# The second gated layer of a macaron transformer block with seven PSUM banks, eight slots and one order over both halves

## The chip, the cores and the metric
The kernel runs on the 8 cores of one Trainium2 chip, each core with its own sequence of 512 tokens and with no traffic between cores. The metric is the device time of one execution in microseconds (us), which is that of the slowest core; lower is better.

## The reference
Each of 8 sequences x (512 x 128, fp32) goes through half a gated feed-forward, an attention block that has a gated layer of its own, and the same half feed-forward again with the same weights:

```python
def _L0_ffn_ref(x, ...):                       # D_IN 128, D_HID 512, ternary weights, a scale per output
    h = silu(_tlin(x, w1_w, w1_s)) * _tlin(x, w2_w, w2_s)
    h = gelu(_tlin(h, h1_w, h1_s))
    h = gelu(_tlin(h, h2_w, h2_s))
    return _tlin(h, w3_w, w3_s)
x = x + 0.5 * _L0_ffn_ref(_layernorm(x), ...)
x = x + _L0_attn_ref(_layernorm(x), ...)       # RMS norms, RoPE, 16 heads, causal softmax, SwiGLU
x = x + 0.5 * _L0_ffn_ref(_layernorm(x), ...)
```

## The kernel before
A core's 512 tokens are two halves j (0 and 1) of 256 tokens. The hidden width of 512 is four chunks c (0 to 3) of 128. Everything is held transposed, hidden unit on the partition, token along the free axis. Each engine's instructions are written out by hand in the order in which it runs them (`@block.tensor`, `@block.scalar`, `@block.vector`, `@block.gpsimd`), and engines wait for each other by semaphores.

**The gated layer.** `f1` is the first feed-forward, `f2` the last layers (the attention's own gated layer "ia", and then the second feed-forward: gated layer "a", hidden layers "h1" and "h2", output "y"). For each unit (j, c) of layer "a" these steps run:
- TensorE makes two products of 128 x 256 in two PSUM banks, called a(j, c) and u(j, c) here: in `f2` by `pe_gated_by_flag` (L314), two matmuls each (L327, L328), whose branch `pe.If` asks whether the weights are exact in the fast format; in `f1` by `pe_gated_whole` (L306).
- ScalarE: silu of a(j, c) into the slot `g` (L335). Here *silu(j, c)*.
- VectorE: u(j, c) times scale times `g` into the slot `hf` (L357). Here *product(j, c)*. It frees the bank of u(j, c).
- ScalarE: `hf` rounded to fp32r into `H` (L341). Here *high(j, c)*.
- GpSimd or VectorE: `hf` minus the rounded part (L380). Here *low(j, c)*. In `f2` chunks 2 and 3 are VectorE's, in `f1` chunk 3 alone.

`g` and `hf` have four slots (`NSLOT`); a unit's silu waits until the low part of the unit four places earlier is written.

**The hidden layer behind it.** `pe_hidden` (L392) makes h1(j, c) of all four chunks of `H`, high and low parts, 8 matmuls of 128 x 256 (L413). For h1(0, 0) TensorE waits first for the bank, then for the low parts of chunks 0 to 2, then takes the branch, and waits for the low part of chunk 3 at that chunk's first matmul.

**Banks.** `last_uses` (L493) gives each PSUM use of `f2` its bank, in TensorE's order. All gated and hidden uses take the next bank of one cycle, 2, 3, 4, 5, 6. `pe_take` (L100) makes TensorE wait until the bank's last user has been read. In layer "a" of half 1 this gives: a(1,2) in bank 5, u(1,2) in 6 behind silu(1,0), a(1,3) in 2 behind product(1,0), u(1,3) in 3, and then h1(0,0) in bank 4, whose last reader is product(1,1). The first feed-forward has a cycle of its own (`first_uses`), banks 0 to 4.

**Flags.** In `f1` VectorE looks for weights that are not exact, TensorE sums what it found, `dve_flag` (L706) writes the flag, and TensorE reads it as a value (`pe_flag_value`) ahead of the last unit of the gated layer. On VectorE the flag of h1 stands behind low(0,3) and product(1,0).

`pe_keep_clock` (L718) issues matmuls of zeros at named places, where TensorE would be idle; there is none between layers "a" and "h1" of `f2`. `place` is the large tile of the softmax, idle in both feed-forwards but for the copy of x and scratch.

## Time and profile before

| | us |
|---|---|
| median of 3 runs (149.23 to 149.40) | 149.24 |
| the profiled execution | 149.17 |
| its slowest core, span from first to last instruction | 147.3 |
| the other cores' spans (0, 2 to 7) | 146.7, 146.7, 145.5, 147.2, 146.9, 146.3, 147.1 |
| TensorE busy, of core 1's span | 129.9 (88%) |
| ScalarE / VectorE / GpSimd busy | 88.4 / 81.5 / 35.6 |

The page is that of core 1, the slowest. The profiled execution is 1.87 us longer than its slowest core's span, and within 0.1 us of the median. Times in the rows are microseconds from the span's start. A row of the timeline that ends in x2 holds two instructions of the kind that follow each other. PE is TensorE, ACT ScalarE, DVE VectorE, POOL GpSimd. PEclk is the granted TensorE clock, 1.00 for 2.4 GHz and 0.50 for 1.2 GHz.

### The profile page before, as it was taken

How to read it: one execution, taken by the hardware profiler on the slowest of the kernel's cores; microseconds unless marked ns; L12 is line 12 of the kernel's file. 1: busy time of each engine (PE TensorE's matmuls, PEld its weight loads, DVE VectorE, ACT ScalarE, POOL GpSimd, SP SyncE). 2: the span in 40 equal slices, each digit the busy share in tenths (PEclk: the TensorE clock that was granted, in tenths of full speed). 3: DMA queues.
4: the chain of work that ended last, by engine and by line, in shares of the span. 5: the costliest groups of instructions: out<-in, count | busy, mean ns of one | idle time of the engine just before them, and what ended most of it. 6: DMA issues, size and time to landing. Idle time of an engine off the chain costs nothing.

```text
span 147.3 us, 3260 instructions; the slowest of 8 cores (145.5 to 147.3 us)
## 1 busy us (share of the span) xinstructions
PE 129.9 (88%) x920; PEld 97.4 (66%) x920; DVE 81.5 (55%) x207; ACT 88.4 (60%) x196; POOL 35.6 (24%) x66
## 2 busy tenths in 40 slices
PE   4696799999888799999999999697699987999992
PEld 1264498899744465567557565445399755999992
DVE  1629567554488479989848911023564767453011
ACT  4034699652466599488728759673352258997520
POOL 6316640000445900013305114230300123300000
PEclk9999999999999999999999999999999999999999
DMA  4767204530100000000000000000000000000002
GB/s 104 173 220 206 85 7 99 117 105 12 64 0 2 0 4 2 0 0 0 2 4 0 0 4 0 0 4 0 2 0 4 0 0 7 0 4 4 4 0 71
DMA packets 2612, 4.84 MB, mean 33 GB/s; under 512 B 672, under 2 KB 1056, under 8 KB 2592
## 3 DMA queue, kind: packets, MB, share of 16 engines
q1 hardware_dynamic: 2448, 4.56, 11.4%
q8 instruction: 13, 0.21, 0.6%
q14 instruction: 7, 0.06, 0.1%
q10 hardware_dynamic: 144, 0.01, 0.1%
HBM read 4.30 MB, written 0.26 MB: 31 GB/s over the span
## 4 chain that ended last, share of the span: by engine, by line
PE 75%; issue 7%; DVE 7%; ACT 6%; DMA 2%; POOL 1%; DVEq 0%; ACTq 0%; POOLq 0%
PE psum L413 19%; PE psum L890 9%; PE psum L447 8%; PE psum L850 7%; PE psum L924 6%; PE psum L311 5%; PE psum L302 4%; PE psum L823 4%; PE psum L852 2%; ACT wide L835 2%; DMA x<-in_x 2%; PE psum L327 2%; PE psum L766 2%; PE psum L722 1%; PE psum L251 1%
## 5 line engine op out<-in xcount | busy, mean ns | idle before, releaser
L413 PE MATMUL psum<-wide,h 128*128 128x256 f32 x256 | 32.0, 285 | 0.8 <-issue 0.5
L413 PEld LDWEIGHTS psum<-wide,h 128*128 128x128 f32 x256 | 31.0, 192 | 1.6 <-issue 1.6
L859 DVE TENSOR_REDUCE neg_max<-psum 128x1 f32<-128x384 f32 (+3 forms) x44 | 25.7, 637 | 4.8 <-PE psum L852 4.3
L901 ACT ACTIVATE place<-psum 128x512 f32<-128x512 f32 x40 | 22.2, 616 | 9.8 <-PE psum L890 9.5
L850 PE MATMUL psum<-wide,qT 128*128 128x512 f32 (+1 forms) x44 | 18.0, 427 | 0.7 <-ACT qT L829 0.4
L912 POOL TENSOR_SCALAR_AFFINE_SELECT place<-place 128x512 f32<-128x512 f32 x16 | 10.0, 635 | 35.6 <-ACT place L901 35.6
L890 PE MATMUL psum<-qT,wide 128*128 128x384 f32 (+2 forms) x64 | 17.9, 356 | 0.5 <-ACT place L901 0.2
L722 PE MATMUL psum<-zero 128*128 128x512 bf16 x44 | 13.0, 421 | 2.0 <-DVE ones L1155 2.0
L183 POOL TENSOR_TENSOR ln_factor<-ln_base,exponent 128x2 f32<-128x2 f32 x8 | 5.6, 694 | 32.2 <-DVE ln_base L163 31.9
L437 ACT ACTIVATE hy<-psum,scales 128x256 f32<-128x256 f32 x16 | 7.6, 476 | 9.2 <-PE psum L413 8.9
L890 PEld LDWEIGHTS psum<-qT,wide 128*128 128x128 f32 x64 | 10.3, 192 | 3.4 <-issue 3.1
L852 PE MATMUL psum<-mask,ident 128*128 128x128 bf16 (+2 forms) x44 | 11.2, 254 | 0.0
L924 PE MATMUL psum<-place,V 128*16 128x256 f32 (+3 forms) x144 | 9.8, 404 | 1.1 <-ACT ctxs L941 1.1
L455 DVE TENSOR_TENSOR x<-x,psum 128x256 f32<-128x256 f32 x6 | 2.5, 421 | 14.3 <-PE psum L447 14.3
L311 PE MATMUL psum<-place,raw_w 128*128 128x256 f32 x32 | 8.0, 388 | 2.5 <-DVE hf L357 2.2
L850 PEld LDWEIGHTS psum<-wide,qT 128*128 128x128 f32 x44 | 8.3, 189 | 2.7 <-issue 2.5
L430 DVE TENSOR_TENSOR wide<-g,wide 128x256 fp32r<-128x256 f32 x16 | 6.7, 424 | 5.9 <-ACT g L424 5.9
L835 ACT ACTIVATE wide<-psum,tables 128x512 fp32r<-128x512 f32 x14 | 8.6, 714 | 1.7 <-PE psum L823 1.7
L335 ACT ACTIVATE g<-psum,scales 128x256 f32<-128x256 f32 x16 | 7.3, 466 | 3.6 <-PE psum L311 2.1
L380 POOL TENSOR_TENSOR wide<-hf,wide 128x256 fp32r<-128x256 f32 x10 | 7.1, 729 | 9.2 <-ACT wide L341 9.2
L357 DVE SCALAR_TENSOR_TENSOR hf<-psum,scales,g 128x256 f32<-128x256 f32 x16 | 7.5, 480 | 2.9 <-ACT g L335 2.2
L852 PEld LDWEIGHTS psum<-mask,ident 128*128 128x128 bf16 x44 | 4.2, 96 | 7.0 <-issue 5.4
(112 smaller groups left out, 206.8 us busy)
## 6 DMA issues: line engine op xcount, KB each, us to landing
raw_h<-in_ffn_h SPq DMA_DIRECT2D x4, 512.0 KB, 5.6
raw_w<-in_ffn_w SPq DMA_DIRECT2D x2, 256.0 KB, 4.0
place<-in_attn_w SPq DMA_DIRECT2D x2, 256.0 KB, 4.0
x<-in_x SPq DMA_DIRECT2D x1, 256.0 KB, 3.0
w<-in_ffn_w SPq DMA_DIRECT2D x1, 256.0 KB, 2.7
wa<-in_attn_qkvo SPq DMA_DIRECT2D x1, 256.0 KB, 3.6
iw<-in_attn_w SPq DMA_DIRECT2D x1, 256.0 KB, 2.6
out_x<-x SPq DMA_DIRECT2D x2, 128.0 KB, 1.7
```

The lines of the kernel that those rows point to most:

```text
L311: pe.matmul(bank, w[:, c * P:(c + 1) * P], self.b.xTw[:, j], start=True, stop=True).then_inc(self.ring.filled, 1)
L413: last = pe.matmul(bank, w[:, k, cols], self.b.H[:, j, src, k, dp], start=(k == 0 and dp == HI), stop=(k == KC - 1 and dp == LO))
L447: last = pe.matmul(bank[:, i * P:(i + 1) * P], self.b.hy[:, j, k, i * P:(i + 1) * P], w[:, k, :], start=(k == 0 and i == 0), stop=(k == KC ...
L722: pe.matmul(psum[:, bank, :], zeros.to_broadcast([P, P]), zeros.to_broadcast([P, S]), start=True, stop=True)
L835: last = act.activation(kz[:, HG * c + r], M.bank(("kT", c)), ACT.Copy, scale=rows[:, r:r + 1])
L850: pe.matmul(heads, qT[:, c, i * P:(i + 1) * P], kz[:, HG * c + r0:HG * c + r0 + n, 0:width], start=True, stop=False)
L852: pe.matmul(heads[:, :, i * P:width], ident16[:, :], mask16[:, :].unsqueeze(1).to_broadcast([P, n, P]), start=False, stop=True).then_inc(X ...
L859: v.tensor_reduce(neg_max[:, c % 2, i, r0:r0 + n], seen, AX_X, ALU.max, negate=True).then_inc(X.read["dve"], 1)
L890: last = pe.matmul(bank[:, col:col + S - j * P if j != 3 else S], kz[:, HG * c + r, j * P:(j + 1) * P], qT[:, c, j * P:S], start=True, sto ...
L901: act.activation(PT[:, c % 2, u], psum[:, score_bank(n), :], ACT.Exp, scale=SCALE).then_inc(exps, 1)
L912: g.affine_select(out=view, in_=view, compare_op=ALU.is_ge, fill=0.0, base=0, pattern=[[0, HG], [1, P]], channel_multiplier=-1).then_inc(m ...
L924: last = pe.matmul(psum[SLOT * r:SLOT * r + NV, bank, first:past], V[:, j, HG * c + r, :], PT[:, c % 2, u, at + first:at + past], start=(j ...
```

## The change
`g` and `hf` lie in `place`, with eight slots each, so that all units of layer "a" have one of their own (in both feed-forwards and in "ia"). In `f2` the uses of layer "a" take banks from a new cycle of seven, `gate_ring`; layers h1 and h2 go on in the old cycle of five, which has now handed out 16 banks rather than 32. `act_gated` runs over both halves at once, in both feed-forwards. In `f2` VectorE has a new order of products and low parts. Line numbers of the functions shift by up to 5.

```diff
 class FfnBuffers:
-    NSLOT = 4
+    NSLOT = 2 * KC
...
-        self.g = sb("g", [P, self.NSLOT, SH], F32)
-        self.hf = sb("hf", [P, self.NSLOT, SH], F32)
+        self.g, self.hf = (t.rearrange("p (n s) -> p n s", s=SH) for t in gate)
...
-    def act_gated(self, act, j, scale, between=None):
-        for c in range(KC + 1):
-            if c < KC:
-                self.act_silu(act, j, c, scale)
-            if between and c in between:
-                between[c]()
-            if c > 0:
-                self.act_gated_hi(act, j, c - 1)
+    def act_gated(self, act, scale, between):
+        units = [(j, c) for j in range(HALVES) for c in range(KC)]
+        for unit, before in zip(units + [None], [None] + units):
+            if unit:
+                self.act_silu(act, *unit, scale)
+            if unit in between:
+                between[unit]()
+            if before:
+                self.act_gated_hi(act, *before)
...
-    uses += gated_uses("a", 0, range(2), ring) + [(("xT", "a", 1), "dve", 7)] + gated_uses("a", 0, range(2, KC), ring)
-    uses += gated_uses("a", 1, range(KC), ring)
+    gate_ring = cycle([2, 3, 4, 5, 6, 1, 0])
+    uses += gated_uses("a", 0, range(2), gate_ring) + [(("xT", "a", 1), "dve", 7)]
+    uses += gated_uses("a", 0, range(2, KC), gate_ring) + gated_uses("a", 1, range(KC), gate_ring)
     for layer in ("h1", "h2"):
         for j in range(HALVES):
             uses += hidden_uses(layer, j, range(KC), ring)
...
+        slots = FfnBuffers.NSLOT * SH
+        gate = [place[:, HID + n * slots:HID + (n + 1) * slots] for n in range(2)]
+        fb = FfnBuffers(sb, H, xTw, gate)
...
-                for j in range(HALVES):
-                    for c in range(KC):
-                        if j > 0 or c > 1:
-                            f2.dve_gated(dve, j, c, scales[:, 1])
-                    f2.dve_gated_lo(dve, j, 2)
-                    f2.dve_gated_lo(dve, j, 3)
+                for j, c in ((0, 2), (0, 3), (1, 0)):
+                    f2.dve_gated(dve, j, c, scales[:, 1])
+                f2.dve_gated_lo(dve, 0, 2)
+                f2.dve_gated(dve, 1, 1, scales[:, 1])
+                f2.dve_gated_lo(dve, 0, 3)
+                for c in (2, 3):
+                    f2.dve_gated(dve, 1, c, scales[:, 1])
+                for c in (2, 3):
+                    f2.dve_gated_lo(dve, 1, c)
```

Banks after the change, by `last_uses`, each with the reader that TensorE waits for: a(1,0) in 3, product(0,0); u(1,0) in 4, silu(0,1); a(1,1) in 5, product(0,1); u(1,1) in 6, silu(0,2); a(1,2) in 1, product(0,2); u(1,2) in 0, silu(0,3); a(1,3) in 2, product(0,3); u(1,3) in 3, silu(1,0). Then h1(0,0) is in bank 3, whose last reader is product(1,3); h1(0,1) in 4, product(1,0); h1(0,2) in 5, silu(1,1); h1(0,3) in 6, product(1,1).

ScalarE in layer "a" of `f2`, before, from silu(0,2) to the table of gelu (L335 is a silu, L341 a high part, L716 the table):

```order
L335 ACTIVATE g<-psum,scales 128x256 [waits last_filled]
L341 ACTIVATE wide<-hf 128x256 [waits last_dve_read]
L335 ACTIVATE g<-psum,scales 128x256 [waits last_filled]
L341 ACTIVATE wide<-hf 128x256 [waits last_dve_read] x2
L335 ACTIVATE g<-psum,scales 128x256 [waits f2_pool_lo_ready,last_filled] x2
L341 ACTIVATE wide<-hf 128x256 [waits last_dve_read]
L335 ACTIVATE g<-psum,scales 128x256 [waits f2_dve_lo_ready,last_filled]
L341 ACTIVATE wide<-hf 128x256 [waits last_dve_read]
L335 ACTIVATE g<-psum,scales 128x256 [waits f2_dve_lo_ready,last_filled]
L716 ACTIVATE warm<-ones 128x1
```

The same place after (L334 is a silu, L340 a high part, L719 the table):

```order
L334 ACTIVATE place<-psum,scales 128x256 [waits last_filled]
L340 ACTIVATE wide<-place 128x256 [waits last_dve_read]
L334 ACTIVATE place<-psum,scales 128x256 [waits last_filled]
L340 ACTIVATE wide<-place 128x256 [waits last_dve_read]
L334 ACTIVATE place<-psum,scales 128x256 [waits last_filled]
L340 ACTIVATE wide<-place 128x256 [waits last_dve_read]
L334 ACTIVATE place<-psum,scales 128x256 [waits last_filled]
L340 ACTIVATE wide<-place 128x256 [waits last_dve_read]
L334 ACTIVATE place<-psum,scales 128x256 [waits last_filled]
L340 ACTIVATE wide<-place 128x256 [waits last_dve_read]
L334 ACTIVATE place<-psum,scales 128x256 [waits last_filled]
L719 ACTIVATE warm<-ones 128x1
```

Silu(1,0) now stands ahead of high(0,3), silus and high parts alternate to the end, and the waits for the low parts are gone. The f1 order moves in the same way.

VectorE in layer "a" of `f2`, behind product(0,1), before (L265 is the low part of x of half 1, L357 a product, L380 a low part):

```order
L265 TENSOR_TENSOR xT<-psum,xT 128x256 [waits f2_xT_hi]
L357 SCALAR_TENSOR_TENSOR hf<-psum,scales,g 128x256 [waits last_act_read,last_filled] x2
L380 TENSOR_TENSOR wide<-hf,wide 128x256 [waits f2_hi_ready] x2
L357 SCALAR_TENSOR_TENSOR hf<-psum,scales,g 128x256 [waits f2_pool_lo_ready,last_act_read,last_filled] x2
L357 SCALAR_TENSOR_TENSOR hf<-psum,scales,g 128x256 [waits f2_dve_lo_ready,last_act_read,last_filled] x2
L380 TENSOR_TENSOR wide<-hf,wide 128x256 [waits f2_hi_ready] x2
```

The same place after:

```order
L264 TENSOR_TENSOR xT<-psum,xT 128x256 [waits f2_xT_hi]
L357 SCALAR_TENSOR_TENSOR place<-psum,scales,place 128x256 [waits last_act_read,last_filled] x3
L380 TENSOR_TENSOR wide<-place,wide 128x256 [waits f2_hi_ready]
L357 SCALAR_TENSOR_TENSOR place<-psum,scales,place 128x256 [waits last_act_read,last_filled]
L380 TENSOR_TENSOR wide<-place,wide 128x256 [waits f2_hi_ready]
L357 SCALAR_TENSOR_TENSOR place<-psum,scales,place 128x256 [waits last_act_read,last_filled] x2
L380 TENSOR_TENSOR wide<-place,wide 128x256 [waits f2_hi_ready] x2
```

Product(1,0) moves ahead of low(0,2), and product(1,1) ahead of low(0,3); in both, product(1,3) is the last product and low(1,2) and low(1,3) follow it.

## Rows read from the trace of the kernel before
**Rows 1.** Spans and granted clock of two late cores.
```profile
core 1: 147.3 us, clock 1.000
...
core 4: 147.2 us, clock 0.988
```

**Rows 2.** Chain of waits, core 1, from 108 us on: start, length, what.
```profile
123.19 0.47 ACT g L335
...
125.16 0.34 issue
125.50 15.62 PE psum L413 x128
141.12 3.59 PE psum L447 x32
```

**Rows 3.** Timeline, core 1: start, length, engine, line; idle and releaser in brackets.
```profile
120.85 0.42 DVE L265 TENSOR_TENSOR xT<-psum,xT 128x256 fp32r<-128x256 f32 x1
...
120.97 0.47 ACT L335 ACTIVATE g<-psum,scales 128x256 f32<-128x256 f32 x1
...
121.35 0.41 ACT L341 ACTIVATE wide<-hf 128x256 fp32r<-128x256 f32 x1
...
121.65 0.47 ACT L335 ACTIVATE g<-psum,scales 128x256 f32<-128x256 f32 x1
...
121.79 0.35 PE L327 MATMUL psum<-xT,w 128*128 128x256 f32 x1 [0.16 <-issue]
...
122.20 0.42 ACT L341 ACTIVATE wide<-hf 128x256 fp32r<-128x256 f32 x1
...
122.29 0.48 DVE L357 SCALAR_TENSOR_TENSOR hf<-psum,scales,g 128x256 f32<-128x256 f32 x1 [0.18 <-PE psum L328]
...
122.34 0.36 PE L327 MATMUL psum<-xT,w 128*128 128x256 f32 x1
...
122.97 0.36 PE L327 MATMUL psum<-xT,w 128*128 128x256 f32 x1
...
123.79 0.35 PE L327 MATMUL psum<-xT,w 128*128 128x256 f32 x1 [0.35 <-ACT g L335]
123.82 0.88 DVE L357 SCALAR_TENSOR_TENSOR hf<-psum,scales,g 128x256 f32<-128x256 f32 x2
...
124.45 0.36 PE L327 MATMUL psum<-xT,w 128*128 128x256 f32 x1 [0.18 <-DVE hf L357]
...
124.96 1.42 POOL L380 TENSOR_TENSOR wide<-hf,wide 128x256 fp32r<-128x256 f32 x2 [2.33 <-ACT wide L341]
...
125.50 3.26 PE L413 MATMUL psum<-wide,h 128*128 128x256 f32 x25 [0.34 <-issue]
...
126.02 0.48 DVE L357 SCALAR_TENSOR_TENSOR hf<-psum,scales,g 128x256 f32<-128x256 f32 x1 [0.19 <-ACT g L335]
...
127.77 0.76 DVE L380 TENSOR_TENSOR wide<-hf,wide 128x256 fp32r<-128x256 f32 x2 [1.27 <-ACT wide L341]
```

**Rows 4.** Timeline of the first gated layer, core 1.
```profile
14.44 1.41 POOL L380 TENSOR_TENSOR wide<-hf,wide 128x256 fp32r<-128x256 f32 x2
14.45 0.81 ACT L341 ACTIVATE wide<-hf 128x256 fp32r<-128x256 f32 x2 [0.74 <-DVE hf L357]
...
15.36 0.77 DVE L380 TENSOR_TENSOR wide<-hf,wide 128x256 fp32r<-128x256 f32 x1 [0.61 <-ACT wide L341]
...
16.45 0.14 DVE L708 TENSOR_SCALAR flag<-psum 1x1 int32<-1x1 f32 x1
...
17.49 1.10 PE L311 MATMUL psum<-place,raw_w 128*128 128x256 f32 x4 [1.02 <-DVE hf L357]
```

**Rows 5.** Core 4 by stretch: length; busy us of PE to POOL; PEclk; DMA.
```profile
9.00:12.00 3.00, 3.00 (x9) 2.36 (x9) 1.90 (x3) 0.84 (x2) 1.04 (x1) 0.50 0.79 258
...
12.50:14.00 1.50, 1.50 (x9) 1.32 (x8) 1.50 (x3) 1.08 (x3) 1.45 (x2) 1.00 0.89 221
```

**Rows 6.** Timeline of TensorE, core 4, ahead of that stretch.
```profile
7.40 0.41 PE L251 MATMUL psum<-ident,xn 128*128 128x128 f32 x2 [1.51 <-DVE xn L192]
```

More of the change, by code:

```diff
@@ L200, with __init__ @@
 class FfnBuffers:
-    NSLOT = 4
-    def __init__(self, sb, H, xTw):
+    NSLOT = 2 * KC
+    def __init__(self, sb, H, xTw, gate):
         self.xn = sb("xn", [P, HALVES, NTH, D], F32)
         self.xT, self.xTw = sb("xT", [P, HALVES, 2, SH], F32R), xTw
-        self.g = sb("g", [P, self.NSLOT, SH], F32)
-        self.hf = sb("hf", [P, self.NSLOT, SH], F32)
+        self.g, self.hf = (t.rearrange("p (n s) -> p n s", s=SH) for t in gate)
         self.t = sb("squares", [P, HALVES, NTH, D], F32)
@@ L609, in build @@
         xTw = place[:, NU * S + 2 * HID:NU * S + 2 * HID + HALVES * SH].rearrange("p (j s) -> p j s", j=HALVES)
-        fb = FfnBuffers(sb, H, xTw)
+        slots = FfnBuffers.NSLOT * SH
+        gate = [place[:, HID + n * slots:HID + (n + 1) * slots] for n in range(2)]
+        fb = FfnBuffers(sb, H, xTw, gate)
         A = Ring(sem, psum, "first", first_uses())
@@ L1093, in _ @@
                 act.wait_ge(loaded["scales"], 16)
-                f1.act_gated(act, 0, scales[:, 0])
-                f1.act_gated(act, 1, scales[:, 0], {KC - 1: lambda: act_table(act, ACT.Gelu)})
+                f1.act_gated(act, scales[:, 0], {(1, KC - 1): lambda: act_table(act, ACT.Gelu)})
                 act_low_halves(act, "h2b")
@@ L1141, in _ @@
                 f2.act_xT(act, "a", 0, None)
-                f2.act_gated(act, 0, scales[:, 0], {1: lambda: f2.act_xT(act, "a", 1, None)})
-                f2.act_gated(act, 1, scales[:, 0], {KC - 1: lambda: act_table(act, ACT.Gelu)})
+                f2.act_gated(act, scales[:, 0], {(0, 1): lambda: f2.act_xT(act, "a", 1, None),
+                                                 (1, KC - 1): lambda: act_table(act, ACT.Gelu)})
                 for j in range(HALVES):
```

## The prediction
> **What bounds the kernel now.** I read the chain of waits first. Near the end it holds one long piece without a stop: 128 matmuls of the hidden layers h1 and h2 from 125.50 to 141.12, and the output's 32 behind them to 144.7 [rows 2]. Every microsecond by which h1(0,0) starts earlier or later is a microsecond at the end, as long as TensorE then runs through. Ahead of that piece the chain leaves TensorE, for ScalarE's silu at 123.19 [rows 2]. The timeline shows why [rows 3]: TensorE starts a unit of the gated layer at 121.79, 122.34 and 122.97, stops for u(1,2) until silu(1,0) has been read (123.79), and again for a(1,3) until product(1,0) has (124.45). These two stops are what the change is about. The layer's last matmuls end at about 125.16, h1(0,0) starts 0.34 later, with nothing to wait for but the branch [rows 2].
>
> **Second gated layer, TensorE.** With seven banks each use of half 1 goes behind something read long before: u(1,2) behind silu(0,3), read at 122.12 (121.65 + 0.47), a(1,3) behind product(0,3), at 122.77 (122.29 + 0.48) [rows 3]. Both stops go. Units follow each other by 0.55 to 0.63 (121.79, 122.34, 122.97), so the last unit starts at about 123.6 instead of 124.45, and TensorE is done with the layer at 124.3 instead of 125.16: 0.85 earlier. With 0.34 behind it, h1(0,0) could start at 124.64, and the change would bring 0.86.
>
> **What is late next.** But the old cycle of five goes on where it stood after 16 uses, and gives h1(0,0) bank 3, that of u(1,3). So TensorE now waits, ahead of the branch, for product(1,3), the last of the eight. Before, it waited for product(1,1), over at 124.70 (123.82 + 0.88), and product(1,3), 126.02 to 126.50, was in nobody's way [rows 3]. When is it over in the new order? Steps from [rows 3]: after a silu the next instruction of ScalarE starts 0.38 later (120.97, 121.35), after a high part 0.30 later (121.35, 121.65). A product starts 0.16 after its silu's end (123.66, 123.82), a second one 0.40 to 0.44 behind it, and a high part 0.10 after its product's end.
> - high(0,2) at 122.20 as before; silu(1,0) 122.51 to 122.98; high(0,3) 122.89 to 123.31; silu(1,1) 123.20 to 123.67.
> - product(1,0) 123.14 to 123.62; low(0,2) behind it to 124.0; product(1,1) 123.95 to 124.43.
> - high(1,0) 123.72; silu(1,2) 124.03 to 124.50; high(1,1) waits for product(1,1), 124.53; silu(1,3) 124.84 to 125.31.
> - low(0,3) on VectorE from 124.4 meets GpSimd's low(1,0) from 124.24, 0.71 long (1.42 for two), and may last to 125.2; product(1,2) then ends by 125.6, in time.
> - product(1,3) starts at 125.5, after silu(1,3), and ends at 126.0.
>
> It is half a microsecond earlier than before, but it now stands in TensorE's way. From its end to the first matmul I take 0.52, the lag of the one wait of this kind in the rows: VectorE's xT over at 121.27, the branch behind the wait, first matmul at 121.79 [rows 3]. The lower bound is 0.15, from a product's end to a matmul without a branch (124.30, 124.45). So h1(0,0) starts at 126.5, bounds 126.1 and 126.7 (product(1,3) at 126.2 if each step costs a tenth more): **+1.0 us** against 125.50, bounds +0.6 and +1.2. The 0.86 won is lost again, and 1.0 more.
>
> **Behind h1(0,0)** nothing new is late. h1(1,0) comes 32 matmuls later, at 130.4, and wants low(1,2) and low(1,3), which were over at 128.53 [rows 3] and come half a microsecond earlier with the table of gelu, whose load follows silu(1,3). The gelu slots wait for parts eight units back, long written. So the lateness reaches the end undiminished.
>
> **The clock.** TensorE would have nothing from 124.3 to 126.5, 2.2 us, where its longest break in this half was 0.35 before [rows 3], and no matmuls of zeros are placed there. On core 4, TensorE was idle for 1.51 us ahead of 7.40, did little between, and the granted clock then fell: 0.50 from 9 to 12, back at 1.00 in the stretch from 12.5 [rows 5, 6]. That cost nothing there, as the first layer waited for others anyway; core 4 ended with the rest [rows 1]. Here the same fall would come on h1, where TensorE is the chain. A stretch of 3 to 4 us at 1.2 GHz makes half of its matmuls late: 1.5 to 2.0 us, less up to 0.5 where it begins inside the wait, and less again since a matmul's cost isn't all clock. I take **+1.4**, bounds 1.0 and 2.0. No row has these matmuls at the low clock; it is nearest to the lower bound, since the stretch will partly fall in the wait. Whether it comes hangs on where the wait lies when the chip looks at a core's activity. That differs between cores, and the slowest of eight counts: by the table's spans all cores but one are within 1.0 of core 1, so one of those seven is enough.
>
> **First gated layer.** Its banks stay. ScalarE now has silu(1,0) ahead of high(0,3), so that high(0,3) ends some 0.28 later than at 15.26, and VectorE's low(0,3) starts at 15.64 instead of 15.36. Behind low(0,3) come product(1,0), the flag at 16.45 and, 0.9 after the flag's end, TensorE's last unit at 17.49 [rows 4]: this is on the path. But low(0,3) took 0.77 where two of its kind take 0.76 [rows 3]: GpSimd's low parts lasted to 15.85, and it ended 0.28 after that, at 16.13. Started at 15.64 it would be over at 16.06 if alone. I take that GpSimd's end still decides: 16.13, **0**. The upper bound is 0.28 (0.77 again from the later start), the lower 0, since product(0,3) and all ahead of it stay. The Trainium skill, SBUF — State Buffer, section "SBUF: two separate sides", says that VectorE with two SBUF inputs and GpSimd take a shared port pair exclusively, for a whole instruction, and that the loser fully blocks. By it the later start costs nothing; if the two shared the ports instead, the cost would be between nothing and 0.28. The lag of 0.28 after GpSimd's end speaks for the rule.
>
> Slots and place: eight slots take away waits that cost nothing (the low parts were ready before the silus), and the same bytes in another tile cost nothing. Layer "ia" keeps its banks, and a(0,0) of layer "a" goes behind the last product of "ia", which the output "iy" had needed already: 0.
>
> **The sum.** 149.17 of the profiled execution (0.07 under the median) + 0 + 1.0 + 1.4 = **151.6 us**.
>
> **Rivals.**
> 1. The same wait without a fall of the clock on a late core: 149.17 + 1.0 = 150.2 (149.8 to 150.4). For it: granted clock 1.000 on core 1 throughout [rows 1], whose breaks were shorter. Against: eight cores, and the break is longer than the one ahead of core 4's fall.
> 2. Faster: h1(0,0) follows TensorE's own last matmul, at 124.64, 149.17 - 0.86 = 148.3. It needs product(1,3) over by 124.1, before silu(1,3) can begin. It decides from there on: each tenth later costs a tenth. Only if the wait is for another reader than I read out of the banks does this come.
> 3. Gain and loss balance: product(1,3) over at 125.0, so 149.2. ScalarE's alternation would have to run a microsecond faster than its rows.
> 4. Slower by the first layer too: 0.28 on top of any of these.
>
> **How the numbers follow.** Forecast (wait and clock) 0.68, rival 1 0.24, rival 2 0.05, rival 3 0.03. Rival 4 only widens. The range takes in both slower cases with their bounds: 149.17 + 0.6 = 149.8 at the low end; at the high end 1.2 + 2.0 would give 152.4, but both extremes at once are unlikely, and I stop at 152.2. About 0.2% (0.3 us) is what a measurement of this kernel can tell from no change: faster 0.06, within 0.03, slower 0.91.
>
> **What would show it.** On TensorE an idle piece of some 2 us ahead of the first L413 of the second half of the program, with product(1,3) as its releaser and no idle ahead of u(1,2) and a(1,3). Product(1,3) near 126.0. PEclk at 0.50 for some 3 us around 126 to 131 on most cores, and matmuls of L413 at up to twice their spacing there. In the first layer, low(0,3) later but the flag where it was. The prediction is wrong if h1(0,0) starts before 125.5, if the last product isn't its releaser, or if the clock stays at 1.00 on the slowest cores.

## The result, and the profile after

| | before | after |
|---|---|---|
| median (4 runs each) | 149.32 us (149.23 to 149.72) | 151.50 us (151.28 to 152.21) |
| ratio after / before, 95% interval | | 1.0157 (1.0132 to 1.0182) |
| the profiled execution | 149.17 | 152.21 |
| span of its slowest core | 147.3 (core 1) | 150.7 (core 7) |

The kernel became 2.2 us slower; the forecast was 151.6. The page after is that of core 7. Its lines on TensorE and on the clock: busy time, share and count, and then the clock in 40 slices of 3.77 us.

```profile
PE 132.6 (88%) x920; PEld 100.0 (66%) x920; DVE 81.0 (54%) x207; ACT 88.9 (59%) x196; POOL 35.9 (24%) x66
...
PEclk9999999999999999999999999999999996599999
```

TensorE ran 920 instructions before too; what is new are the two slices at 6 and 5. They lie at 124 to 132 us, at the start of h1, as forecast. Span and mean clock of three cores (those of before are in [rows 1]):

```profile
core 1: 146.5 us, clock 1.000
...
core 4: 148.5 us, clock 1.000
...
core 7: 150.7 us, clock 0.977
```

The other five cores have 0.988 or 0.989. In the three runs timed beside the profiled one, five, seven and eight of the eight cores have 0.988 or 0.989; the eighth core of the second has 0.977.

Chain of waits of core 7 from layer "a" on (start, length, what), which answers to [rows 2]:

```profile
124.49 0.98 POOLq L1019
125.47 0.72 issue
126.19 18.28 PE psum L413 x128
144.47 3.59 PE psum L447 x32
...
148.15 0.42 DVE x L455
```

The same 128 matmuls took 15.62 in [rows 2] and take 18.28 here, and 0.72 of TensorE's own time stands ahead of them. Timeline of core 7 (start, length, engine, line; idle time before and its releaser in brackets), which answers to [rows 4], then a place in the attention (L893 is a matmul of the scores, L904 the exponential behind it), then what answers to [rows 3]:

```profile
14.19 1.41 POOL L380 TENSOR_TENSOR wide<-place,wide 128x256 fp32r<-128x256 f32 x2
...
15.38 0.50 DVE L380 TENSOR_TENSOR wide<-place,wide 128x256 fp32r<-128x256 f32 x1 [0.89 <-ACT wide L340]
...
16.20 0.14 DVE L711 TENSOR_SCALAR flag<-psum 1x1 int32<-1x1 f32 x1
...
17.24 1.10 PE L310 MATMUL psum<-place,raw_w 128*128 128x256 f32 x4 [1.02 <-DVE place L357]
...
70.70 0.47 PE L893 MATMUL psum<-qT,wide 128*128 128x512 f32 x1
...
71.27 1.18 ACT L904 ACTIVATE place<-psum 128x512 f32<-128x512 f32 x2 [0.18 <-PE psum L893]
...
120.35 0.42 DVE L264 TENSOR_TENSOR xT<-psum,xT 128x256 fp32r<-128x256 f32 x1
...
121.28 0.36 PE L326 MATMUL psum<-xT,w 128*128 128x256 f32 x1 [0.17 <-issue]
...
121.84 0.35 PE L326 MATMUL psum<-xT,w 128*128 128x256 f32 x1
...
122.47 0.36 PE L326 MATMUL psum<-xT,w 128*128 128x256 f32 x1
...
123.02 0.33 PE L326 MATMUL psum<-xT,w 128*128 128x256 f32 x1
...
123.41 0.28 PE L327 MATMUL psum<-xT,w 128*128 128x256 f32 x1
...
123.78 0.41 DVE L380 TENSOR_TENSOR wide<-place,wide 128x256 fp32r<-128x256 f32 x1
123.79 1.67 POOL L380 TENSOR_TENSOR wide<-place,wide 128x256 fp32r<-128x256 f32 x2 [1.66 <-ACT wide L340]
...
124.28 0.46 ACT L334 ACTIVATE place<-psum,scales 128x256 f32<-128x256 f32 x1
...
124.91 0.48 DVE L357 SCALAR_TENSOR_TENSOR place<-psum,scales,place 128x256 f32<-128x256 f32 x1 [0.24 <-ACT place L334]
...
126.19 6.13 PE L413 MATMUL psum<-wide,h 128*128 128x256 f32 x27 [2.50 <-POOL wide L380]
```

In layer "a" everything is to be read from one instruction, VectorE's low part of x of half 1 (L265 before, at 120.85 in [rows 3]; L264 here, at 120.35), since cores and runs start at different times. Called *xT of half 1* from here on. The four units of half 1 follow each other without a stop: 121.28, 121.84, 122.47, 123.02. TensorE is done at 123.69 and then idle for 2.50. Silu(1,3) ends at 124.74, product(1,3) at 125.39, and h1(0,0) starts 0.80 later. The trace names GpSimd as releaser, whose low parts ended at 125.46. The product is the other candidate, and experiments 1 and 3 decide between them.

The stretches of 2 us on core 7: length, busy us (and instructions) of PE, PEld, DVE, ACT, POOL, then the granted clock, the DMA share and GB/s.

```profile
124.00:126.00 2.00, 0.00 (x0) 0.00 (x0) 1.15 (x3) 1.98 (x4) 1.46 (x2) 0.87 0.00 0
126.00:128.00 2.00, 1.81 (x8) 1.81 (x9) 0.76 (x2) 0.85 (x4) 0.00 (x0) 0.50 0.00 0
128.00:130.00 2.00, 2.00 (x12) 2.00 (x11) 0.43 (x1) 0.84 (x2) 0.00 (x0) 0.50 0.00 0
130.00:132.00 2.00, 2.00 (x11) 2.00 (x11) 0.43 (x1) 1.07 (x3) 0.00 (x0) 0.50 0.03 8
132.00:134.00 2.00, 2.00 (x18) 2.00 (x18) 0.43 (x2) 1.45 (x4) 0.00 (x0) 0.93 0.00 0
```

The same on core 4, which had the same idle piece and no fall:

```profile
126.00:128.00 2.00, 1.32 (x11) 1.32 (x12) 0.76 (x2) 1.35 (x5) 0.00 (x0) 1.00 0.00 0
128.00:130.00 2.00, 2.00 (x19) 2.00 (x18) 0.53 (x2) 1.76 (x5) 0.00 (x0) 1.00 0.03 8
```

At 2.4 GHz 19 matmuls of h1 fit in 2 us, at 1.2 GHz 11 or 12. TensorE is busy for all of the 2 us in both; only the count tells them apart.

**Where the time went.** The table has four distances, read on all eight cores of each profiled execution. They leave out the start: f1's h1(0,0) comes at 16.6 to 18.5 us before and at 16.8 to 18.7 after, by core.

| distance, us | before | after |
|---|---|---|
| first layer: VectorE's last reduction for the flag of h1, to the flag | 3.58 to 3.70 | 3.62 to 3.70 |
| middle: f1's h1(0,0) to xT of half 1 | 102.35 to 102.40 | 102.07 to 102.13 |
| xT of half 1 to f2's h1(0,0) | 4.65 | 5.84 |
| f2's h1(0,0) to the last addition | 19.30 | 19.30 (2 cores), 20.78 to 20.81 (5 cores), 21.96 (core 7) |

The forecast's base with the differences of the usual core is 149.17 - 0.27 + 1.19 + 1.50 = 151.59; the median is 151.50. Core 7 had 2.66 in place of 1.50, which is why the profiled execution, at 152.21, is the slowest of the four.

**When h1(0,0) starts.** In the kernel before, the reader of its bank, product(1,1), ends at 124.70 and h1(0,0) starts at 125.50 (both in [rows 3]): 0.80, the lag found above behind product(1,3). It is 0.80 (0.797 to 0.799) on all eight cores of before. So h1(0,0) hung on its bank before the change too, although TensorE's last matmul was only 0.34 back and the trace calls that piece "issue". The experiments below bear this out with other readers.

### The profile page after: what moved, and what is told of

Same layout as the page of the kernel before. It is cut to its first block, busy times and chain, and to the rows that moved or that the text cites. A ratio compares the mean times of both kernels' runs of the same rounds, so it can differ in the third digit from the quotient of the medians.

```text
span 150.7 us, 3240 instructions; the slowest of 8 cores (146.5 to 150.7 us)
## 1 busy us (share of the span) xinstructions
PE 132.6 (88%) x920; PEld 100.0 (66%) x920; DVE 81.0 (54%) x207; ACT 88.9 (59%) x196; POOL 35.9 (24%) x66
## 4 chain that ended last, share of the span: by engine, by line
PE 73%; ACT 9%; issue 6%; DVE 5%; DMA 2%; POOL 1%; POOLq 1%; DVEq 0%; ACTq 0%
PE psum L413 20%; PE psum L893 9%; PE psum L447 7%; PE psum L853 7%; PE psum L927 6%; PE psum L301 4%; PE psum L310 4%; PE psum L826 4%; PE psum L855 2%; DMA x<-in_x 2%; ACT wide L838 2%; PE psum L769 2%; PE psum L725 1%; PE psum L250 1%; ACT place L424 1%
## 5 line engine op out<-in xcount | busy, mean ns | idle before, releaser
L413 PE MATMUL psum<-wide,h 128*128 128x256 f32 x256 | 34.6, 299 | 3.0 <-POOL wide L380 2.5
L413 PEld LDWEIGHTS psum<-wide,h 128*128 128x128 f32 x256 | 33.6, 207 | 3.8 <-issue 3.8
L904 ACT ACTIVATE place<-psum 128x512 f32<-128x512 f32 x40 | 22.2, 616 | 9.5 <-PE psum L893 9.3
L893 PE MATMUL psum<-qT,wide 128*128 128x384 f32 (+2 forms) x64 | 17.9, 356 | 0.3
L725 PE MATMUL psum<-zero 128*128 128x512 bf16 x44 | 13.5, 434 | 2.0 <-DVE ones L1157 2.0
L893 PEld LDWEIGHTS psum<-qT,wide 128*128 128x128 f32 x64 | 10.3, 192 | 3.1 <-issue 2.8
L430 DVE TENSOR_TENSOR wide<-place,wide 128x256 fp32r<-128x256 f32 x16 | 6.7, 424 | 10.4 <-ACT place L424 10.4
L422 ACT ACTIVATE wide<-psum,scales 128x256 fp32r<-128x256 f32 x16 | 7.7, 483 | 4.8 <-PE psum L413 4.3
L334 ACT ACTIVATE place<-psum,scales 128x256 f32<-128x256 f32 x16 | 7.5, 466 | 3.6 <-PE psum L310 2.1
L380 POOL TENSOR_TENSOR wide<-place,wide 128x256 fp32r<-128x256 f32 x10 | 7.4, 755 | 8.5 <-ACT wide L340 8.5
L357 DVE SCALAR_TENSOR_TENSOR place<-psum,scales,place 128x256 f32<-128x256 f32 x16 | 7.6, 479 | 2.7 <-ACT place L334 1.7
```

Source lines behind the costliest of these rows:

```text
L413: last = pe.matmul(bank, w[:, k, cols], self.b.H[:, j, src, k, dp], start=(k == 0 and dp == HI), stop=(k == KC - 1 and dp == LO))
L725: pe.matmul(psum[:, bank, :], zeros.to_broadcast([P, P]), zeros.to_broadcast([P, S]), start=True, stop=True)
L893: last = pe.matmul(bank[:, col:col + S - j * P if j != 3 else S], kz[:, HG * c + r, j * P:(j + 1) * P], qT[:, c, j * P:S], start=True, sto ...
L904: act.activation(PT[:, c % 2, u], psum[:, score_bank(n), :], ACT.Exp, scale=SCALE).then_inc(exps, 1)
```

## The experiments

The theory: h1(0,0) stands in the bank of u(1,3), waits there for product(1,3), and the idle piece costs a fall of the clock besides. Rivals were that GpSimd's low parts hold h1(0,0), that the slots or the new order cost something, and that the fall is not what makes the 1.5. The kernel before was timed on the chips of these runs at 149.47 (experiments 1, 2, 3, 6), 149.06 (4, 5, 7, 8) and 149.58 (9 to 11). An edit is against the changed kernel where nothing else is said.

**1. The hidden layers' cycle moved by one.** h1(0,0) goes to bank 4, last read by product(1,0). All later uses of the cycle move by one with it; nothing else changes.

```diff
     uses += gated_uses("a", 0, range(2, KC), gate_ring) + gated_uses("a", 1, range(KC), gate_ring)
+    for _ in range(1):
+        next(ring)
     for layer in ("h1", "h2"):
```

> The changed kernel, but the hidden layers' cycle of five skips one bank, so that h1(0,0) lies in bank 4 behind product(1,0) and no longer in bank 3 behind product(1,3); nothing else differs. Theory (the bank of h1(0,0) makes TensorE wait for the last product): the idle piece of 2.5 us ahead of h1(0,0) goes, h1(0,0) starts 3.7 to 3.9 us after the start of VectorE's low part of x of half 1 (5.84 in the changed kernel, 4.65 before), the granted clock stays at 1.00 behind it, and the time is 148.1 to 148.5 us. Rival (the releaser that the trace names, GpSimd's low(1,1), or the new order itself makes the start late): the distance stays at 5.8, the clock falls as in the changed kernel, and the time stays near 151.5.

Measured: 147.98 us, 0.9895 (0.9854 to 0.9936) of before. Timeline of core 1:

```profile
122.68 0.48 DVE L357 SCALAR_TENSOR_TENSOR place<-psum,scales,place 128x256 f32<-128x256 f32 x1 [0.38 <-PE psum L327]
...
123.44 0.28 PE L327 MATMUL psum<-xT,w 128*128 128x256 f32 x1
...
123.82 1.71 POOL L380 TENSOR_TENSOR wide<-place,wide 128x256 fp32r<-128x256 f32 x2 [1.66 <-ACT wide L340]
123.96 2.29 PE L413 MATMUL psum<-wide,h 128*128 128x256 f32 x17 [0.24 <-issue]
...
124.93 0.48 DVE L357 SCALAR_TENSOR_TENSOR place<-psum,scales,place 128x256 f32<-128x256 f32 x1 [0.24 <-ACT place L334]
```

TensorE goes on 0.24 after its own last matmul, 1.57 before GpSimd's low parts are over (125.53) and 1.45 before product(1,3) is. So GpSimd's parts, which are the same here, do not hold h1(0,0). Product(1,0), the new reader of its bank, ends at 123.16, and h1(0,0) starts 0.80 later, on all eight cores: it hangs on its bank here as well, and not on the last matmul. From xT of half 1 to h1(0,0) it is 3.58 instead of 5.84, and all eight cores have 19.30 behind it. Against this version one bank number is the whole loss: 2.26 of wait and 1.5 of clock, 3.76 together; the medians differ by 3.5 (151.50 and 147.98), and by 4.0 in experiments 10 and 11, side by side.

**2. Matmuls of zeros in the idle piece.** They keep TensorE busy and leave the wait as it is.

```diff
-              "cT 0": 1, "wo 0": 2, "wo": 3, "xT ia": 4, "xT a": 4}
+              "cT 0": 1, "wo 0": 2, "wo": 3, "xT ia": 4, "xT a": 4, "h1": 8}
...
                 f2.pe_gated_by_flag(pe, "a", 1, (w1, w2), (raw_w1, raw_w2), inexact_w)
+                pe_keep_clock(pe, "h1")
```

> The changed kernel with eight matmuls of zeros on TensorE between the gated layer and h1(0,0), some 1.7 us; the wait for product(1,3) stays. Theory (the fall of the clock is a cost of its own, 1.5 us on a core that has it, and comes from the idle piece): h1(0,0) starts where it did, 5.8 us after the low part of x of half 1, the granted clock stays at 1.00, 128 matmuls and the output take 19.3 us from h1(0,0)'s start to the last addition on every core, and the time is 150.0 to 150.3. Rival (the clock falls for another reason, such as the heat or load of all cores together): core clocks of 0.989 and 20.8 us stay, time 151.5 or more.

Measured: 149.95 us, 1.0031 (1.0017 to 1.0046) of before. Timeline of core 7 (L725 are the zeros):

```profile
123.85 1.92 PE L725 MATMUL psum<-zero 128*128 128x512 bf16 x8
...
125.21 0.48 DVE L357 SCALAR_TENSOR_TENSOR place<-psum,scales,place 128x256 f32<-128x256 f32 x1 [0.24 <-ACT place L334]
...
126.50 1.69 PE L413 MATMUL psum<-wide,h 128*128 128x256 f32 x12 [0.74 <-POOL wide L380]
```

The product still ends 0.81 ahead of h1(0,0), xT of half 1 is still 5.85 ahead of it, and the tail is 19.30 on all eight cores. The fall of the clock by itself is 1.50 by the distances (20.8 to 19.30). The medians give 1.55 (151.50 to 149.95), but were not timed side by side; experiments 9 and 11 were, and give 151.74 - 149.56 - 0.39 of lag = 1.79. What remains over before is 149.17 - 0.27 + 1.19 = 150.09 by the table, and 149.95 was measured; against the kernel before on the same chip, 149.47, it is 0.48 where the table gives 0.92.

**3. The kernel before, with only h1(0,0) put in the last unit's bank.** The opposite of 1: five banks, four slots, the old order. The cycle skips four, and h1(0,0) falls in bank 3.

```diff
     uses += gated_uses("a", 1, range(KC), ring)
+    for _ in range(4):
+        next(ring)
     for layer in ("h1", "h2"):
```

> The kernel before, with its own order, four slots and five banks, but with the hidden layers' cycle moved by four, so that h1(0,0) lies in the bank of u(1,3). Theory (the bank alone costs): TensorE waits for product(1,3), which ends 5.65 us after the start of the low part of x of half 1, and starts 0.5 to 0.8 later, at 6.2 to 6.5 instead of 4.65; the idle piece of about 2 us makes the clock fall on some cores: 150.9 to 151.1 without a fall, 152.4 to 152.6 with it. Rival (the lateness comes from the new order of silus and products, the bank hardly matters): 149.3.

Measured: 153.41 us, 1.0261 (1.0235 to 1.0287) of before. Timeline of core 2:

```profile
126.83 0.48 DVE L357 SCALAR_TENSOR_TENSOR hf<-psum,scales,g 128x256 f32<-128x256 f32 x1 [0.18 <-ACT g L335]
...
128.12 6.14 PE L413 MATMUL psum<-wide,h 128*128 128x256 f32 x37 [2.14 <-DVE hf L357]
```

The collision alone, without any other part of the change, makes the kernel slower. The lag is again 0.80 to 0.81, and here the trace names the product. From xT of half 1 it is 6.46, 1.81 more than before; six cores have 20.60 to 20.79 behind h1(0,0), two 19.30. The sum, 149.17 + 1.81 + 1.47 = 152.45, is 1.0 under what was measured: in each run two or more cores had a mean clock of 0.977, more time at 1.2 GHz than 0.989. In the profiled execution those are cores 2 and 5, and the trace shows where the second stretch lay: at 8.5 to 12.0 us on core 2 and at 8.0 to 11.4 on core 5, in the first gated layer, and the tail has but one (20.74 and 20.79). Core 2 was late at f1's h1(0,0) as well, at 19.30, 0.83 behind core 1 of before; core 5 wasn't (18.47), so the early stretch alone does not make a core late. With 0.83, 1.81 and 1.44 the profiled execution is explained (153.22 against 149.17). Where the second stretch lay in the timed runs isn't known.

**4. Banks alone.** The kernel before with the cycle of seven for layer "a", and the hidden cycle moved so that h1(0,0) doesn't collide.

```diff
-    uses += gated_uses("a", 0, range(2), ring) + [(("xT", "a", 1), "dve", 7)] + gated_uses("a", 0, range(2, KC), ring)
-    uses += gated_uses("a", 1, range(KC), ring)
+    gate_ring = cycle([2, 3, 4, 5, 6, 1, 0])
+    uses += gated_uses("a", 0, range(2), gate_ring) + [(("xT", "a", 1), "dve", 7)]
+    uses += gated_uses("a", 0, range(2, KC), gate_ring) + gated_uses("a", 1, range(KC), gate_ring)
+    for _ in range(1):
+        next(ring)
```

> The kernel before with the seven banks for the second gated layer and nothing else of the change, and the hidden layers' cycle skips one bank, so that h1(0,0) is in bank 4 behind product(1,0). Theory (without the new order VectorE reaches product(1,0) at 3.0 to 3.5 us after its low part of x, and the lag from a product to h1(0,0) is 0.8 as in the runs so far): TensorE's two stops go, and h1(0,0) starts at 4.2 to 4.3 us (4.65 before; 3.58 with banks, slots and order together): 149.0 to 149.1 us. Rival (banks alone do the whole): 3.6 and 148.4.

Measured: 148.67 us, 0.9980 (0.9957 to 1.0003). h1(0,0) comes 0.40 earlier (4.25), on every core; the middle stays at 102.38. The interval takes in no change at all. TensorE's last matmul of the layer ends 0.90 earlier (3.41 in place of 4.31), but h1(0,0) gets only 0.40 of it, since product(1,0) ends at 3.45 in the old order, and it starts 0.80 behind that.

**5. Slots alone.** The kernel before with eight slots in `place`.

```diff
 class FfnBuffers:
-    NSLOT = 4
+    NSLOT = 2 * KC
...
-        self.g = sb("g", [P, self.NSLOT, SH], F32)
-        self.hf = sb("hf", [P, self.NSLOT, SH], F32)
+        self.g, self.hf = (t.rearrange("p (n s) -> p n s", s=SH) for t in gate)
```

> The kernel before with the eight slots in the softmax's tile and nothing else of the change. In all kernels with the change's slots and order, the stretch from h1(0,0) of the first feed-forward to the low part of x of half 1 in the second takes 102.1 us, in those without 102.4. Theory (the slots bring this, through ScalarE's four slot waits of the first layer, which are four instructions fewer): 102.1 here, 4.65 from there to h1(0,0) as before, time 149.0 to 149.1. Rival (the new order of silus in the first layer brings it): 102.4 and 149.3.

Measured: 148.72 us, 0.9969 (0.9947 to 0.9991). 4.65 from xT of half 1 to h1(0,0), as before, and low(0,3) of f1 takes 0.65 to 0.78 as before. But the middle is 102.10 to 102.16: here the 0.27 is already.

**6. Slots and order, old banks.** The changed kernel with the five-bank cycle of before all the way; h1(0,0) is in bank 4 behind product(1,1).

```diff
-    gate_ring = cycle([2, 3, 4, 5, 6, 1, 0])
-    uses += gated_uses("a", 0, range(2), gate_ring) + [(("xT", "a", 1), "dve", 7)]
-    uses += gated_uses("a", 0, range(2, KC), gate_ring) + gated_uses("a", 1, range(KC), gate_ring)
+    uses += gated_uses("a", 0, range(2), ring) + [(("xT", "a", 1), "dve", 7)] + gated_uses("a", 0, range(2, KC), ring)
+    uses += gated_uses("a", 1, range(KC), ring)
```

> The changed kernel with the old cycle of five banks for the second gated layer: eight slots and the new order stay, h1(0,0) is in bank 4 behind product(1,1) as before the change. Theory (the order alone takes away most of TensorE's two stops, since silu(1,0) and product(1,0) come 0.7 earlier, and the seven banks are what brought the collision): h1(0,0) 4.1 to 4.3 us after the low part of x of half 1 (4.65 before), clock 1.00, time 148.6 to 149.0. Rival (without seven banks the order gains nothing): 4.65 and 149.0 to 149.3.

Measured: 148.47 us, 0.9931 (0.9906 to 0.9956). Timeline of core 5:

```profile
123.81 0.48 DVE L357 SCALAR_TENSOR_TENSOR place<-psum,scales,place 128x256 f32<-128x256 f32 x1
...
125.09 3.13 PE L413 MATMUL psum<-wide,h 128*128 128x256 f32 x24 [0.67 <-DVE place L357]
```

Product(1,1) ends at 124.29, h1(0,0) starts 0.80 later: the same lag behind another product of the same kind. It is 4.31 from xT of half 1, 0.34 less than before. The middle is 102.07 to 102.14 on seven cores and 102.48 on core 5, where TensorE stood 0.38 longer once, at 29.2 us in f1's hidden layers. So order and slots gain; the banks as the change deals them out lose.

**7. Where the 0.27 in the middle comes from.** Experiment 1 with four waits on a semaphore that was fulfilled long before, ahead of f1's gelus on ScalarE. They replace in number the waits of f1 that the slots had made superfluous, and change no order and no data.

```diff
                 act_low_halves(act, "h2b")
+                for _ in range(WAITS):
+                    act.wait_ge(dve_consts, 1)
                 for j in range(HALVES):
```

> The kernel of e1_hidden_banks_moved with four more waits on ScalarE ahead of the gelus of the first feed-forward, on a semaphore that is long there, so that ScalarE's program has as many instructions as before the change from there on. Theory (the 0.27 us in the attention hang on where ScalarE's instructions lie in its program, not on slots or order): the stretch takes 102.4 again, time 148.2 to 148.4. Rival (slots, their place or the order bring it): 102.1 and 148.0.

Measured: 147.95 us, 0.9924 (0.9903 to 0.9945), on a chip where before is 149.06. The middle is 102.33 to 102.41 on all cores: the 0.27 is gone. On core 1 of this run and of experiment 1, the engines' instructions lie within 0.06 us of each other from f1's h1(0,0) up to the place shown next, so no delay of the four waits themselves is carried there. The place where it goes and comes, first in the kernel before (timeline of core 1):

```profile
70.95 0.47 PE L890 MATMUL psum<-qT,wide 128*128 128x512 f32 x1
...
71.79 1.09 ACT L901 ACTIVATE place<-psum 128x512 f32<-128x512 f32 x2 [0.46 <-PE psum L890]
```

and here, core 1 too:

```profile
70.88 0.47 PE L896 MATMUL psum<-qT,wide 128*128 128x512 f32 x1
...
71.73 1.09 ACT L907 ACTIVATE place<-psum 128x512 f32<-128x512 f32 x2 [0.46 <-PE psum L896]
```

From the matmul's end to the exponential it is 0.37 and 0.38 in these two, and 0.10 in the changed kernel (70.70 + 0.47 to 71.27, above). The four instructions stand 50 us ahead of that place. So what changed is not what ScalarE does there, but where its instructions lie in its program. The lag has moved rather than gone: of two neighbouring pairs of exponentials, the first has 0.38 and the second 0.10 in before and in experiments 3, 4 and 7, whose programs have such waits, and the first 0.10 and the second 0.38 in all others, on every core. Only at the first pair does it hold TensorE. The traces also record an 8 KB instruction transfer (queue 14) that begins 0.6 to 1.0 behind the end of the long lag each time: 53.95 to 54.32 after f1's h1(0,0) in those four, and 55.26 to 55.96 in the others. That this transfer has to do with the lag is not shown: no experiment moved it by itself.

Product(1,0) ends 0.05 later here than in experiment 1 (2.84 and 2.79 from xT of half 1), and h1(0,0) starts 0.06 later, though TensorE's last matmul ends where it did: once more 0.80 behind the reader.

**8. The lag of 0.80: without the branch.** From here on experiment 2 is the base, which keeps the clock out. h1(0,0) takes no branch on the flag; the path for weights that are not exact is left out for that chunk.

```diff
+            if (self.ring.uses[0][0], layer, j, c) == (("xT", "ia", 0), "h1", 0, 0):
+                for k in range(KC):
+                    if k == KC - 1:
+                        self.lo_of((before, j, k)).wait(pe, (before, j, k))
+                    for dp in (HI, LO):
+                        last = pe.matmul(bank, w[:, k, cols], self.b.H[:, j, src, k, dp],
+                                         start=(k == 0 and dp == HI), stop=(k == KC - 1 and dp == LO))
+                last.then_inc(self.ring.filled, 1)
+                continue
             with pe.If(inexact != 0):
```

> The kernel of e2_zeros_in_the_wait, with the wait for product(1,3) and the eight matmuls of zeros, but h1(0,0) alone is computed without the branch on the flag (the path for weights that are not exact is left out for this one chunk). Theory (the 0.8 us from the last product's end to the first matmul are the branch behind the wait): the lag falls to 0.15 to 0.3, h1(0,0) starts 5.2 to 5.35 us after the low part of x of half 1 instead of 5.85, time 149.3 to 149.5. Rival (the lag is the wake-up of TensorE after a wait of this length, whatever follows): 0.8 and 149.95.

Measured: 149.59 us, 1.0038 (1.0018 to 1.0058), on a chip where before is 149.06. Timeline of core 6 (L405 are h1(0,0)'s matmuls):

```profile
125.24 0.48 DVE L357 SCALAR_TENSOR_TENSOR place<-psum,scales,place 128x256 f32<-128x256 f32 x1 [0.24 <-ACT place L334]
...
126.27 1.19 PE L405 MATMUL psum<-wide,h 128*128 128x256 f32 x8 [0.48 <-POOL wide L380]
```

The lag is 0.55, so the branch is 0.25 of the 0.80, where the expectation had it make nearly all of it. Something else is left: [rows 3] has 0.15 from a product's end to a matmul without a branch.

**9. The lag: the wait for the bank put last.** In the changed kernel TensorE waits for the bank first, and then passes three waits for low parts that were fulfilled long before.

```diff
         for c in chunks:
-            bank = self.ring.pe_take(pe, (layer, j, c), SH)
             cols = slice(c * P, (c + 1) * P)
             if c == 0:
                 for k in range(KC - 1):
                     self.lo_of((before, j, k)).wait(pe, (before, j, k))
+            bank = self.ring.pe_take(pe, (layer, j, c), SH)
             with pe.If(inexact != 0):
```

> The kernel of e2_zeros_in_the_wait, but h1(j,0) waits for the low parts of chunks 0 to 2 first and for its bank last; so nothing but the branch stands between the wait for product(1,3) and the first matmul. Without the branch the lag was still 0.55. Theory (the rest of the lag are the three waits behind the bank's, each some 0.1 though long fulfilled): from the last product's end to h1(0,0) 0.5 to 0.55 instead of 0.80, as for the wait behind the low part of x (0.52), and 5.55 to 5.6 us from that low part's start; time 0.25 under e2, 149.2 to 149.7 by chip. Rival (the number of waits costs nothing): 0.80 and as e2.

Measured: 149.56 us, 1.0011 (0.9990 to 1.0032). Timeline of core 3:

```profile
125.13 0.48 DVE L357 SCALAR_TENSOR_TENSOR place<-psum,scales,place 128x256 f32<-128x256 f32 x1 [0.24 <-ACT place L334]
...
126.03 2.18 PE L413 MATMUL psum<-wide,h 128*128 128x256 f32 x16 [0.35 <-DVE place L357]
```

The lag is 0.41 on every core (0.42 by the rounded lines), 0.39 less than in experiment 2: 0.13 for each fulfilled wait that stands behind the one that comes last. And the trace now names the product. The 0.80 is 0.39 for three waits, 0.25 for the branch and 0.16 for the rest, if the three simply add up; that 0.16 agrees with the 0.15 of [rows 3], which is no part of this sum. The times, 1.0031 of before in experiment 2 and 1.0011 here, have intervals that overlap, so these prices are read from the traces and not from the medians.

**10 and 11. Experiment 1 and the changed kernel again, side by side.** Experiment 1 is the version that beats both kernels, so it was timed once more.

> The kernel of e1_hidden_banks_moved again, with more rounds, for the interval of the version that beats both: theory (0.27 from the place of ScalarE's instructions and 1.07 from h1(0,0)'s start): 1.2 to 1.4 us under the kernel before, ratio 0.990 to 0.992. Rival (its 148.0 was a chance of few runs): ratio 0.995 or more.

> The changed kernel again, beside the other two on one chip: theory: 151.3 to 152.3 us, h1(0,0) 5.84 after the low part of x of half 1, and a granted clock of 0.99 or less on most cores, 0.98 on one now and then. Rival (the fall of the clock hangs on the chip): clock 1.00 and 150.0.

Measured: 147.74 us (147.35 to 148.30, 6 runs), 0.9886 (0.9864 to 0.9907) of before, and 151.74 us (150.93 to 152.78, 4 runs), 1.0148 (1.0101 to 1.0196). All distances repeat: 102.12 and 3.58 with 19.30 on all cores, and 102.12 and 5.84 with 19.30 on cores 3 and 6, 20.77 to 20.81 on five, 21.96 on core 0.

The distances side by side:

| kernel | middle | reader of h1(0,0)'s bank, its end | xT of half 1 to h1(0,0) | h1(0,0) to the end | us | share of before, same chip |
|---|---|---|---|---|---|---|
| before | 102.38 | product(1,1), 3.85 | 4.65 | 19.30 | 149.32 | 1 |
| banks alone, moved (4) | 102.38 | product(1,0), 3.45 | 4.25 | 19.30 | 148.67 | 0.998 |
| slots alone (5) | 102.12 | product(1,1), 3.85 | 4.65 | 19.30 | 148.72 | 0.997 |
| slots and order (6) | 102.12 | product(1,1), 3.51 | 4.31 | 19.30 | 148.47 | 0.993 |
| all, moved (1, 10) | 102.12 | product(1,0), 2.79 | 3.58 | 19.30 | 147.98, 147.74 | 0.990, 0.989 |
| all, moved, four waits (7) | 102.37 | product(1,0), 2.84 | 3.64 | 19.30 | 147.95 | 0.992 |
| changed (and 11) | 102.11 | product(1,3), 5.04 | 5.84 | 20.8 | 151.50, 151.74 | 1.016, 1.015 |
| before, collision alone (3) | 102.37 | product(1,3), 5.66 | 6.46 | 20.7 | 153.41 | 1.026 |

The ends are counted from xT of half 1, too. In every row h1(0,0) starts 0.80 behind the reader, whether TensorE's last matmul lies 0.2 or 2.5 us back. So what the change's idea is worth at h1(0,0), 1.07 (4.65 to 3.58), is what the reader gains: product(1,0) in place of product(1,1), and product(1,0) itself 0.66 earlier by the order. Banks (0.40) and order (0.34) bring less one by one.

The distances do not give the times to the tenth. Against the kernel before on the same chip, all kernels but that of experiment 3 are 0 to 0.6 us faster than their distances say (experiment 10: 149.58 - 0.26 - 1.07 = 148.25, measured 147.74). The start, ahead of f1's h1(0,0), is not among the distances; that it is the reason isn't shown.

## Why the prediction was right, and where it wasn't

**The two stops of TensorE, right.** Read from xT of half 1, the units were to start at 0.94, 1.49, 2.12 and about 2.75 (121.79, 122.34, 122.97, 123.6, less 120.85). They start at 0.93, 1.49, 2.12 and 2.67. The layer's last matmul was to end at 3.45 and ends at 3.34. What the stops cost was misread, though: "h1(0,0) starts 0.34 later, with nothing to wait for but the branch" is not so, as it started 0.80 behind product(1,1), the reader of its bank. The 0.86 that the end of the stops was to bring is therefore no price of theirs; where the collision is out of the way the gain is 1.07, by product(1,0).

**What is late next, right in kind.** Product(1,3) holds h1(0,0). That it is the bank is shown twice: experiment 1 takes the collision out of the changed kernel, experiment 3 puts it into the kernel before. The working by single steps of ScalarE and VectorE put the product's end at 5.15 after xT of half 1, and it was at 5.04. One step in it went the other way round: low(0,3) was to meet GpSimd's low(1,0) already running, and to last to 125.2. VectorE started first, by 0.01 (123.78 against 123.79), took 0.41 as if alone, and GpSimd's pair took 1.67 where [rows 3] has 1.42. It changed nothing, as silu(1,3) comes last anyway.

**The lag, mis-sized.** "From its end to the first matmul I take 0.52, the lag of the one wait of this kind in the rows": it was 0.80 on every core. It is not of this kind. Behind the wait for x at 121.27 stand the branch and one fulfilled wait, for the bank of a(1,0) (`pe_take` inside the branch); the three prices would make it 0.54, and it is 0.51 to 0.52. Behind the wait for this bank stand three fulfilled waits and the branch, and experiment 9 prices each wait at 0.13. The term was 1.0 and measured 1.19 (0.28 more by the lag, 0.11 less by the product), at the edge of its bounds, 0.6 to 1.2. The order of the waits stands in `pe_hidden`, and the whole lag stood in the rows: product(1,1) over at 124.70, h1(0,0) at 125.50. The prediction has both numbers and did not put them together, as TensorE's last matmul at 125.16 seemed to explain the start.

**The clock, right in kind and nearly in size.** 1.4 taken, 1.50 measured on five of eight cores by the distances, 1.55 to 1.79 by medians. The guess that whether it falls differs between cores holds: two cores in each of the two profiled executions had no fall after the same 2.50 us of idleness, and one core in each had a longer one, 2.66 in all. In experiment 3, after 2.14 us, two cores had no fall either. The reasoning that the slowest of eight decides holds for the one stretch; when the longer one falls to the slowest core, it is in the time too (152.21).

**Behind h1(0,0), right.** Nothing else is late: with no fall of the clock it is 19.30 to the end, as before, in every kernel (19.27 in experiment 8, without the branch).

**First gated layer, right, and for the reason given.** Low(0,3) started 0.28 later against its neighbours and ended where it did: 15.13 + 0.78 = 15.91 on core 7 before, 15.38 + 0.50 = 15.88 after, all of that core being 0.03 earlier. Both ends are 0.28 behind GpSimd's. The flag is at 3.58 to 3.70 before and 3.62 to 3.70 after. On cores 1, 3 and 6 low(0,3) came when GpSimd was nearly done, took 0.42 to 0.43, and the flag is at 3.62, 0.04 later than on the cores of before that have 3.58. Whichever comes second is the one that gets longer. VectorE's ends 0.28 behind GpSimd's end, where it takes 0.41 alone; in `f2` GpSimd's low(1,0) ends 0.59 behind VectorE's end, where it takes 0.73 alone. In both, all but the first 0.13 to 0.14 runs when the other is over. The rule of the Trainium skill, SBUF — State Buffer, section "SBUF: two separate sides", that one of the two engines blocks the other for a whole instruction, is what this shows, but for that first piece.

**Slots and place, wrong.** That eight slots take away waits that cost nothing holds in the layer itself (experiment 5: 4.65 and no other flag). But the four waits of f1 that it takes from ScalarE's program moved the attention by 0.27, fifty microseconds later, as experiment 7 shows by putting four back. No term of the sum had it, and none of the rivals.

**The sum.** The two misses, +0.19 at the wait (of which the lag is 0.28) and -0.27 in the middle, nearly cancel, and the clock's +0.1 leaves the 151.6 where it is. That forecast and median agree to 0.1 us is in part this luck.

**The rivals.** The wait without a fall (150.2) is what experiment 2 makes of it, at 149.95. The faster one (148.3) is what experiment 1 makes of it: 147.98 and 147.74. Its condition was product(1,3) over by 124.1 or another reader of the bank, and the second is what moving the cycle does. Its mechanism, that h1(0,0) then follows TensorE's own last matmul, did not come: it follows product(1,0) by 0.80.

## What to carry to other kernels

When one stage of a ring gets more buffers, look at the next stage's first use: which buffer it falls on, and who reads that one last; here one number in a cycle turned 1.1% faster into 1.6% slower. Put the wait that will be fulfilled last behind the others, and count an idle piece on TensorE ahead of a long run of matmuls twice, once as itself and once for the clock. A releaser named in a trace is the last event ahead of the start, and with an unexplained lag behind it, it is worth an experiment. The same holds for "issue": before calling a start free, add up the waits and branches that the sequencer passes, from the end of each reader that it waits for.

## What the hardware showed that I had not expected

- A wait that is already fulfilled costs TensorE 0.13 us when it stands behind the wait that holds it, a branch on a value 0.25, and the rest of the way from VectorE's end to the first matmul is 0.16. Together they put h1(0,0) 0.80 behind the reader of its bank, also where TensorE is busy until 0.24 ahead of it.
- After 2.50 us of idleness the granted clock fell from 2.4 to 1.2 GHz on six of eight cores, stayed on two, and lasted once longer than on the others; after 2.14 us it fell on six of eight, too; one fall costs 1.5 us of the matmuls behind it, the longer one 2.66.
- Eight matmuls of zeros, 1.92 us in the 2.5 us of idleness, keep the clock on all eight cores of the profiled execution.
- Four fulfilled waits on ScalarE, 50 us ahead, change the lag from a matmul's end to one exponential from 0.10 to 0.38 us, and that of the next pair from 0.38 to 0.10; the end moves with the first by 0.27.
- Where VectorE's and GpSimd's low parts meet, the one that comes first takes what it takes alone (0.41 for VectorE), and the other gets longer (1.67 in place of 1.42 for GpSimd's two; 0.50 to 0.78 for VectorE's one).
